# A GRU's start: weights fetched gate by gate, folded tiles fetched in one transfer, bias columns turned on TensorE

## The chip, the cores and the metric

One core of one Trainium2 chip. The metric is the device time of one execution, in microseconds; three runs of the kernel before gave 3067.95, 3068.08 and 3071.53, median 3068.08.

## The reference, cut to what matters

```python
def cell(h, x):                                   # h [64, 512], 64 time steps
    gi = x @ W_ih + b_ih
    gh = h @ W_hh + b_hh
    i_r, i_z, i_n = jnp.split(gi, 3, axis=-1)
    h_r, h_z, h_n = jnp.split(gh, 3, axis=-1)
    r = jax.nn.sigmoid(i_r + h_r)
    z = jax.nn.sigmoid(i_z + h_z)
    n = jnp.tanh(i_n + r * h_n)
    return (1.0 - z) * n + z * h

x = x + gru(initial_state=cond, inputs=x)         # x [64, 64, 512]
ada = (cond @ ada_w + ada_b)[:, None, :]          # six modulation vectors of 512
x = x + transformer_block(x, ada, qkv_w, ...)     # 16 heads of 128, MLP of 2048
```

All tensors are float32.

## The kernel before, in words

`gru_then_transformer` runs `recurrence` (L32 on, 705 us of the span) and then `transformer` (L449 on), which the change leaves alone. Between the two stands a DRAM tensor, `res_dram`, that holds x plus the GRU's output, and `gate_dram`, `adaT`, the modulation.

The recurrence takes 64 steps in 32 pairs. A state h of 64 rows by 512 is folded onto 128 partitions: partitions 0 to 63 hold columns 0 to 255, partitions 64 to 127 columns 256 to 511 (`fold(c)`, L117). All gate arithmetic works on such [128, 256] tiles. TensorE holds the order of work by hand:

- `turn_h(d)` (L354) transposes h in two pieces; ScalarE (`take_hT`, L224) and VectorE (L281) copy them to `hT`.
- `turn_x()` (L358) transposes the input of two steps, `x_pair` [128, 512] (step 2p on partitions 0 to 63, step 2p+1 on the rest), into `ps_xT`. ScalarE casts that to `xT_hi` in float32r (L229), VectorE subtracts to `xT_lo` (L286).
- `project_x(g, ks)` (L363) is the input product of gate g for a pair, three matmuls of 512 columns for each k chunk (hi·hi, hi·lo, lo·hi of x and the weights), 36 a pair. `project_h(g, s)` (L371) is the hidden product, in plain float32: 8 matmul calls, recorded as 16.
- A step is the hidden products R, N, Z; input products of the next pair; turn_h; more input products. On an even step `turn_x` for the next pair stands ahead of the hidden products.

ScalarE copies input products from PSUM (`take_gi`, four copies), runs the sigmoids and the tanh; VectorE adds, multiplies and makes h; GpSimd adds the biases to the input products (`add_bias`) and the residual (`add_res`, which waits for `x_res[d]`, for h and for the last store from `xh[d]`). SP stores `xh` and loads `x_res` and `x_pair` for later steps; every such tile goes as two transfers of 64 rows (L133, L156, L162), on SP's queue q1.

Ahead of the loop SP issues, in this order: h from `cond` (2 transfers), x_pair (2), `w_ih` in four transfers of 128 whole rows of 1536 columns (L141), `w_hh` in four (L143), `x_res` (4), and, once `w_ih` is split, `ada_w` in six of 1 MB (L149). ScalarE issues on its own queue, q10, twelve bias transfers, each a broadcast of 256 numbers to 64 partitions (L221), later x_pair of pair 1 (L247), and, after `take_gi(R, 0)`, `adab_col` (six transfers of 512 single elements, L253) and `adab_gate` (L256). ScalarE casts `w_ih` chunk by chunk to `wih_hi` (L250), VectorE subtracts to `wih_lo` (L307), TensorE multiplies all three gates for each chunk, waits for all of `w_hh` and enters the loop. `adab_col` and `adab_gate` are read in the last pair only (L292, L298).

Of the kernel before, what the change touches and what calls it, by code (L numbers as in the profile page):

```python
# [5 lines left out]
ALU = mybir.AluOpType  # L6
# [25 lines left out]
def recurrence(nc, x, cond, w_ih, w_hh, b_ih, b_hh, ada_w, ada_b, res_dram, gate_dram, adaT, ident):  # L32
# [15 lines left out]
    with ctx:  # L48
# [14 lines left out]
        gru_raw = raw[:, 0:KC * G3].rearrange("p (c n) -> p c n", n=G3)  # L63
# [3 lines left out]
        x_pair = sb("x_pair", [P, D])  # L67
# [13 lines left out]

        adab_col = sb("adab_col", [P, 6, KC])
# [11 lines left out]
        s_wraw = [sem(f"s_wraw{c}") for c in range(KC)]  # L94
        s_whh = sem("s_whh")
        s_whi, s_wlo = sem("s_whi"), sem("s_wlo")
        s_bias_in, s_bias, s_h0 = sem("s_bias_in"), sem("s_bias"), sem("s_h0")
        s_xpair, s_xres = sem("s_xpair"), [sem(f"s_xres{d}") for d in range(2)]
# [12 lines left out]
        s_adab, s_condT, s_gate_st = sem("s_adab"), sem("s_condT"), sem("s_gate_st")  # L111

# [15 lines left out]
        @block.sync  # L128
        def _(sp):
            def load_res(p, d):  # L130
                for c in range(2):
                    parts, cols = fold(c)
                    sp.dma_start(x_res[d][parts, :], x[:, 2 * p + d, cols]).then_inc(s_xres[d], 16)  # L133

            for c in range(2):
                parts, cols = fold(c)
                sp.dma_start(h[1][parts, :], cond[:, cols]).then_inc(s_h0, 16)
            for e in range(2):
                sp.dma_start(x_pair[e * B:(e + 1) * B, :], x[:, e, :]).then_inc(s_xpair, 16)
            for c in range(KC):  # L140
                sp.dma_start(gru_raw[:, c], w_ih[c * P:(c + 1) * P, :]).then_inc(s_wraw[c], 16)  # L141
            for c in range(KC):
                sp.dma_start(whh[:, c], w_hh[c * P:(c + 1) * P, :]).then_inc(s_whh, 16)  # L143
            for d in range(2):
                load_res(0, d)
            sp.wait_ge(s_whi, KC)
            sp.wait_ge(s_wlo, KC)
            for i in range(6):
                sp.dma_start(ada_raw[:, i], ada_w[:, i * D:(i + 1) * D].rearrange("(k p) n -> p k n", p=P))\  # L149
                    .then_inc(s_ada_raw, 16)  # L150
            for s in range(T):
                p, d = s // 2, s % 2
                sp.wait_ge(s_xh, s + 1)
                for c in range(2):
                    parts, cols = fold(c)
                    sp.dma_start(res_dram[:, s, cols], xh[d][parts, :]).then_inc(s_store[d], 16)  # L156
                if p + 1 < PAIRS:
                    load_res(p + 1, d)
                if d == 0 and p + 2 < PAIRS:
                    sp.wait_ge(s_xtr, p + 2)  # L160
                    for e in range(2):
                        sp.dma_start(x_pair[e * B:(e + 1) * B, :], x[:, 2 * (p + 2) + e, :]).then_inc(s_xpair, 16)  # L162
            sp.wait_ge(s_ada, 6)
            for i in range(2):
                sp.dma_start(gate_dram[i], gate_sb[i * B:(i + 1) * B, :]).then_inc(s_gate_st, 16)
            for d in range(2):
                sp.wait_ge(s_store[d], 32 * PAIRS)
            sp.wait_ge(s_gate_st, 32)

        @block.gpsimd  # L170
        def _(pool):
# [13 lines left out]
            def add_res(s):  # L185
                p, d = s // 2, s % 2
                pool.wait_ge(s_h, s + 1)
                pool.wait_ge(s_xres[d], 32 * (p + 1))
                wait(pool, s_store[d], 32 * p)
                nc.gpsimd.tensor_tensor(xh[d][:], x_res[d][:], h[d][:], ALU.add).then_inc(s_xh, 1)  # L190

            pool.wait_ge(s_bias, 2)
            pool.wait_ge(s_bias_in, 12 * 16)
# [22 lines left out]
        def _(act):  # L216
            for tile, b, g in ((bias_r, b_ih, R), (bias_r_hh, b_hh, R), (bias_n, b_ih, N), (bias_hn, b_hh, N),
                               (bias_z, b_ih, Z), (bias_z_hh, b_hh, Z)):
                for c in range(2):
                    first = COL[g] + c * HD  # L220
                    act.dma_start(tile[fold(c)[0], :], b[first:first + HD].partition_broadcast(B))\  # L221
                        .then_inc(s_bias_in, 16)
# [16 lines left out]

            take_hT(0)  # L240
# [3 lines left out]
            act.wait_ge(s_xtr, 1)  # L244
            take_xT()
            for e in range(2):
                act.dma_start(x_pair[e * B:(e + 1) * B, :], x[:, 2 + e, :]).then_inc(s_xpair, 16)  # L247
            for c in range(KC):
                act.wait_ge(s_wraw[c], 16)
                nc.scalar.copy(wih_hi[:, c, :], gru_raw[:, c]).then_inc(s_whi, 1)  # L250
            take_gi(R, 0)
            for i in range(6):
                act.dma_start(adab_col[:, i, :], ada_b[i * D:(i + 1) * D].rearrange("(k p) -> p k", p=P),  # L253
                              allow_slow_non_contiguous=True).then_inc(s_adab, 16)
            for i in range(2):
                act.dma_start(adab_gate[i * B:(i + 1) * B, :],  # L256
                              ada_b[(2 + 3 * i) * D:(3 + 3 * i) * D].partition_broadcast(B)).then_inc(s_adab, 16)
            for s in range(T):
                p, d = s // 2, s % 2
                if d == 0:  # L260
                    if p + 1 < PAIRS:
# [3 lines left out]
                    take_gi(N, p)  # L265
# [14 lines left out]
        def _(dve):  # L280
# [20 lines left out]
            take_hT(0)  # L301
            dve.wait_ge(s_xT_hi, 1)
            take_xT_lo()
            for c in range(KC):
                dve.wait_ge(s_wraw[c], 16)
                dve.wait_ge(s_whi, c + 1)
                nc.vector.tensor_tensor(wih_lo[:, c, :], gru_raw[:, c], wih_hi[:, c, :].bitcast(F32),  # L307
                                        ALU.subtract).then_inc(s_wlo, 1)
            dve.wait_ge(s_bias_in, 12 * 16)
            for bias, more in ((bias_r, bias_r_hh), (bias_z, bias_z_hh)):  # L310
                nc.vector.tensor_tensor(bias[:], bias[:], more[:], ALU.add).then_inc(s_bias, 1)
            for s in range(T):
                p, d = s // 2, s % 2
                old, new = h[1 - d], h[d]
                if d == 0 and p + 1 < PAIRS:
                    dve.wait_ge(s_xT_hi, p + 2)
                    take_xT_lo()
                dve.wait_ge(s_gate, 3 * s + 1)
                dve.wait_ge(s_gi[R], s + 1)
                nc.vector.tensor_tensor(ar[:], ps_gate[R][:, 0:HD], gi_r[p % 2][d][:], ALU.add).then_inc(s_ar, 1)  # L320
# [24 lines left out]
                if p == PAIRS - 1:  # L345
                    if d == 0:
                        dve.wait_ge(s_adab, 8 * 16)
# [5 lines left out]
        def _(pe):  # L353
# [4 lines left out]
            def turn_x():  # L358
                for k in range(KC):
                    last = nc.tensor.transpose(ps_xT[:, k * P:(k + 1) * P], x_pair[:, k * P:(k + 1) * P], ident[:])  # L360
# [10 lines left out]
            def project_h(g, s):  # L371

                for k in (0, 2, 1, 3):
                    if g == R and k < 2:
# [22 lines left out]
            pe.wait_ge(s_h0, 32)  # L397
            turn_h(1)
            pe.wait_ge(s_xpair, 32)
            turn_x()  # L400
            pe.wait_ge(s_xT_hi, 1)
            pe.wait_ge(s_xT_lo, 1)
            for k in range(KC):
                pe.wait_ge(s_whi, k + 1)
                pe.wait_ge(s_wlo, k + 1)
                for g in range(3):
                    project_x(g, [k])
            pe.wait_ge(s_condT, 2)
            pe.wait_ge(s_whh, 16 * KC)

            for s in range(T):
                p, d = s // 2, s % 2
                last = p == PAIRS - 1
                if d == 0 and not last:
                    pe.wait_ge(s_xpair, 32 * (p + 2))
                    pe.wait_ge(s_xT_lo, p + 1)
                    turn_x()
                for g in (R, N, Z):
# [840 lines left out]
```

## Time and profile before

| | |
|---|---|
| median of 3 runs | 3068.08 us |
| the profiled execution's own time | 3067.07 us |
| its span | 3065.2 us |
| mean granted clock of TensorE | 0.993 of full |
| TensorE / VectorE / ScalarE / GpSimd busy | 98% / 44% / 34% / 16% of the span |
| recurrence ends, transformer begins | about 705 us |

Times in the rows are microseconds from the span's start unless marked ns. PE is TensorE's matmuls, PEld its weight loads, DVE VectorE, ACT ScalarE, POOL GpSimd; SPq and ACTq are the DMA issues of SP and ScalarE. An engine's idle time ahead of a group stands in brackets with what ended it; "issue" means nothing that the profile shows.

### The profile page before, as it was taken

What the parts mean: (1) busy time and instruction counts of PE and PEld (TensorE: products, weight loads), DVE (VectorE), ACT (ScalarE), POOL (GpSimd) and SP (SyncE); (2) the same over time, 40 slices, a digit from 0 to 9 for tenths busy, and PEclk for the clock granted to TensorE, in tenths of its full rate; (3) what the DMA queues carried; (4) which work ended last, traced back from release to release, by engine and by line L of the source; (5) the groups of instructions that cost most, each with busy time, mean ns of one, the idle gap of its engine ahead of it and who ended that gap; (6) DMA issues with size and microseconds to landing.
All of it is one profiled execution on the core that took longest, in us unless ns stands there. A gap on an engine that the chain in (4) does not pass through costs nothing.

```text
span 3065.2 us, 49220 instructions
## 1 busy us (share of the span) xinstructions
PE 2994.4 (98%) x20496; PEld 2379.3 (78%) x20496; DVE 1350.3 (44%) x2124; ACT 1041.4 (34%) x1808; POOL 490.7 (16%) x681
## 2 busy tenths in 40 slices
PE   6999999995999999999999999999999999999999
PEld 4766667664888888878888888888888878888887
DVE  3443444434334464463345635434464363344633
ACT  3333334333323333342223433323333342333332
POOL 1322222221000121040002202100022040002302
PEclk9999999997999999999999999999999999999999
DMA  6111111114112133141122323211133141122321
GB/s 208 39 39 42 39 42 36 41 30 119 42 46 73 59 101 103 52 138 46 53 65 83 107 83 105 85 46 60 59 96 118 49 132 45 56 63 80 110 76 62
DMA packets 169020, 224.35 MB, mean 73 GB/s; under 512 B 25568, under 2 KB 100192, under 8 KB 168800
## 3 DMA queue, kind: packets, MB, share of 16 engines
q1 hardware_dynamic: 156128, 219.86, 23.1%
q10 hardware_dynamic: 12672, 1.36, 0.4%
q8 instruction: 162, 2.65, 0.4%
q14 instruction: 58, 0.48, 0.1%
HBM read 195.74 MB, written 25.43 MB: 72 GB/s over the span
## 4 chain that ended last, share of the span: by engine, by line
issue 38%; PE 33%; POOL 4%; DMA 2%; DVE 1%; SPq 0%; ACT 0%; POOLq 0%; DVEq 0%; ACTq 0%
PE ps_u L1133 30%; PE ps_pv L1221 1%; PE ps_s L1195 1%; POOL y L932 1%; DMA gt<-gate_dram 1%; POOL y L906 1%; DMA res_dram<-xr 1%; POOL y L935 0%; PE ps_pt L1204 0%; POOL rstd L920 0%; POOL y L909 0%; PE ps_ln L1230 0%; POOL xr L926 0%; DVE wv_lo L1029 0%; POOL veps L916 0%
## 5 line engine op out<-in xcount | busy, mean ns | idle before, releaser
L1133 PE MATMUL ps_u<-xnT_hi,wq_hi 128*128 128x512 f32 x768 | 308.9, 402 | 4.6 <-DVE xnT_lo L1122 4.6
L1133 PE MATMUL ps_u<-xnT_hi,wq_lo 128*128 128x512 f32 x768 | 300.7, 392 | 0.0
L1133 PE MATMUL ps_u<-xnT_lo,wq_hi 128*128 128x512 f32 x768 | 299.9, 390 | 0.0
L906 POOL TENSOR_TENSOR y<-y,gt 128x512 f32<-128x512 f32 x32 | 45.0, 1405 | 1355.1 <-DVE y L1083 1354.0
L1000 ACT CAST at_hi<-ps_pv 128x512 fp32r<-128x512 f32 x128 | 68.7, 589 | 546.9 <-PE ps_pv L1221 546.9
L1083 DVE TENSOR_TENSOR y<-ps_u,y 128x512 f32<-128x512 f32 x192 | 131.8, 688 | 229.7 <-PE ps_u L1133 229.7
L1133 PE MATMUL ps_u<-wo_hi,at_hi 128*128 128x512 f32 x576 | 224.9, 390 | 1.8 <-issue 1.8
L1133 PE MATMUL ps_u<-wo_lo,at_hi 128*128 128x512 f32 x576 | 224.1, 389 | 0.0
L1133 PE MATMUL ps_u<-wo_hi,at_lo 128*128 128x512 f32 x576 | 224.1, 389 | 0.0
L1133 PE MATMUL ps_u<-xnT_hi,wk_hi 128*128 128x512 f32 x512 | 205.9, 402 | 0.0
L1133 PE MATMUL ps_u<-wv_hi,xnT_hi 128*128 128x512 f32 x512 | 203.2, 397 | 1.3 <-DVE wv_lo L1029 1.3
L978 ACT ACTIVATE v<-ps_u,f1b 128x512 f32<-128x512 f32 x128 | 88.2, 689 | 334.5 <-PE ps_u L1133 334.5
L1133 PE MATMUL ps_u<-xnT_hi,wk_lo 128*128 128x512 f32 x512 | 200.5, 392 | 0.0
L1133 PE MATMUL ps_u<-wv_hi,xnT_lo 128*128 128x512 f32 x512 | 199.7, 390 | 0.0
L1133 PE MATMUL ps_u<-xnT_lo,wk_hi 128*128 128x512 f32 x512 | 199.4, 390 | 0.0
L1133 PE MATMUL ps_u<-wv_lo,xnT_hi 128*128 128x512 f32 x512 | 199.2, 389 | 0.0
L1038 DVE TENSOR_TENSOR v<-ps_u,bv 128x512 f32<-128x512 f32 x128 | 87.8, 689 | 204.3 <-PE ps_u L1133 192.7
L1133 PEld LDWEIGHTS ps_u<-xnT_hi,wq_hi 128*128 128x128 f32 x768 | 144.6, 188 | 36.8 <-DVE wk_lo L1029 5.0
L1133 PEld LDWEIGHTS ps_u<-xnT_hi,wq_lo 128*128 128x128 f32 x768 | 144.6, 188 | 31.7
L1133 PEld LDWEIGHTS ps_u<-xnT_lo,wq_hi 128*128 128x128 f32 x768 | 144.9, 189 | 28.2
L962 ACT ACTIVATE kT<-ps_u,qkvb 128x512 f32<-128x512 f32 x128 | 88.1, 688 | 207.9 <-PE ps_u L1133 207.9
L1029 DVE TENSOR_TENSOR wq_lo<-raw,wq_hi 128x1024 fp32r<-128x1024 f32 x64 | 81.5, 1274 | 175.0 <-ACT wq_hi L950 174.9
(172 smaller groups left out, 6343.6 us busy)
## 6 DMA issues: line engine op xcount, KB each, us to landing
raw<-in_L_cond_qkv_w_dram SPq DMA_DIRECT2D x120, 512.0 KB, 3.7
raw<-in_L_cond_ffn_w_dram SPq DMA_DIRECT2D x64, 512.0 KB, 3.6
raw<-in_L_cond_out_w_dram SPq DMA_DIRECT2D x40, 512.0 KB, 3.5
xr<-res_dram SPq DMA_DIRECT2D x64, 256.0 KB, 2.8
x_res<-in_x_dram SPq DMA_DIRECT2D x128, 64.0 KB, 2.3
res_dram<-xh SPq DMA_DIRECT2D x128, 64.0 KB, 2.0
gt<-gate_dram SPq DMA_DIRECT2D x64, 128.0 KB, 3.2
res_dram<-xr SPq DMA_DIRECT2D x32, 256.0 KB, 2.0
```

The lines of the kernel that those rows point to most:

```text
L906: nc.gpsimd.tensor_tensor(y[:, t, :], y[:, t, :], gt[n2 % 2][:], ALU.mult).then_inc(s_gated, 1)
L932: nc.gpsimd.tensor_tensor(y[:, t, :], y[:, t, :], kT[1][:, t % FIN, :], ALU.mult).then_inc(s_end_gated, 1)
L962: nc.scalar.activation((qT, kT)[w][i % 2][:, hd, :], bank(st)[:], ACT.Identity, bias=qkvb[:, w * H + q * HQ + hd:w * H + q * HQ + hd + 1]) ...
L978: nc.scalar.activation(v_sb[n % 2][:], bank(st)[:], ACT.Gelu, bias=bias)
L1000: nc.scalar.copy(to[:, :, s, :], ps_pv[s][:].rearrange("p (x t) -> p x t", t=T)).then_inc(s_at_hi, 1)
L1029: nc.vector.tensor_tensor(dst[1], raw[n % RAW][:].rearrange("p (k n) -> p k n", k=k), dst[0].bitcast(F32), ALU.subtract).then_inc(s_w_lo, 1)
L1038: nc.vector.tensor_tensor(v_sb[t % 2][:], bank(st)[:], bv[:], ALU.add).then_inc(s_dve_took, 1)
L1083: done_y = nc.vector.tensor_tensor(y[:, t, :], bank(st)[:], bias[:] if first else y[:, t, :], ALU.add)
L1133: last = nc.tensor.matmul(bank(st)[:], a(ha, k), w(hw, k), start=(k == 0 and i == 0), stop=(k == KC - 1 and i == 2))
L1195: last = nc.tensor.matmul(ps_s[e * T:(e + 1) * T, col:col + T], q_half[:, 2 * c + e, tok:tok + T], k_half[:, 2 * c + e, tok:tok + T], star ...
L1221: last = nc.tensor.matmul(ps_pv[s][half * T:(half + 1) * T, to], v_sb[i][keys, d:d + T], pT[keys, x:x + T], start=True, stop=True)
```

## The change: what it does, and the diff

- The `w_ih` and `w_hh` transfers are cut by gate (128 rows of 4 × 512 columns, 1 MB) in place of by chunk of rows; three each. SP's order becomes x_pair(0), w_ih R, h, w_ih N and Z, x_pair(1), w_hh R, N, Z, `adab_rows`, x_res, `adab_gate`, then `ada_w`.
- Casts and subtractions work on half a gate; the input product of pair 0 goes gate by gate; the hidden product of step 0 waits for its own gate's weights.
- h, x_pair, x_res, the store of xh and the bias tiles go as one transfer each, over 128 partitions, where there were two of 64. The DRAM side is a view with the fold (2) outermost, then 64 rows, then the columns.
- `x_pair` has two buffers with a semaphore each, and a pair is loaded one `turn_x` earlier.
- `ada_b` comes in as 24 rows of 128 and one transpose on TensorE (into `ps_gate_n`) and a VectorE copy make `adab_col`; the six transfers of single elements go. `adab_gate` moves from ScalarE's queue to SP's.
- In the loop, on even steps: TensorE does `turn_x` behind the hidden product R, ScalarE takes N's input product ahead of the cast to `xT_hi`, VectorE makes `ar` ahead of `xT_lo`. At the beginning x is turned ahead of h.

```diff
@@ -60,11 +60,11 @@
-        gru_raw = raw[:, 0:KC * G3].rearrange("p (c n) -> p c n", n=G3)
+        gru_raw = raw[:, 0:KC * G3].rearrange("p (g k n) -> p g k n", g=3, k=KC)
...
-        x_pair = sb("x_pair", [P, D])
+        x_pair = [sb(f"x_pair{i}", [P, D]) for i in range(2)]
@@ -79,6 +79,7 @@
+        adab_rows = sb("adab_rows", [6 * KC, P])
@@ -91,11 +92,11 @@
-        s_wraw = [sem(f"s_wraw{c}") for c in range(KC)]
-        s_whh = sem("s_whh")
+        s_wraw = [sem(f"s_wraw{g}") for g in "rnz"]
+        s_whh = [sem(f"s_whh_{g}") for g in "rnz"]
...
-        s_xpair, s_xres = sem("s_xpair"), [sem(f"s_xres{d}") for d in range(2)]
+        s_xpair, s_xres = ([sem(f"s_{n}{i}") for i in range(2)] for n in ("xpair", "xres"))
@@ -109,6 +110,7 @@
+        s_rows, s_rowsT, s_cols = sem("s_rows"), sem("s_rowsT"), sem("s_cols")
@@ -127,44 +129,52 @@
+            def folded(rows):
+                return rows.rearrange("b (c n) -> c b n", c=2)
+
...
-                for c in range(2):
-                    parts, cols = fold(c)
-                    sp.dma_start(x_res[d][parts, :], x[:, 2 * p + d, cols]).then_inc(s_xres[d], 16)
-
-            for c in range(2):
-                parts, cols = fold(c)
-                sp.dma_start(h[1][parts, :], cond[:, cols]).then_inc(s_h0, 16)
-            for e in range(2):
-                sp.dma_start(x_pair[e * B:(e + 1) * B, :], x[:, e, :]).then_inc(s_xpair, 16)
-            for c in range(KC):
-                sp.dma_start(gru_raw[:, c], w_ih[c * P:(c + 1) * P, :]).then_inc(s_wraw[c], 16)
-            for c in range(KC):
-                sp.dma_start(whh[:, c], w_hh[c * P:(c + 1) * P, :]).then_inc(s_whh, 16)
+                sp.dma_start(x_res[d][:], folded(x[:, 2 * p + d, :])).then_inc(s_xres[d], 16)
+
+            def load_pair(p):
+                sp.dma_start(x_pair[p % 2][:], x[:, 2 * p:2 * p + 2, :].rearrange("b e n -> e b n"))\
+                    .then_inc(s_xpair[p % 2], 16)
+
+            def gate_rows(w, g):
+                return w[:, COL[g]:COL[g] + D].rearrange("(k p) n -> p k n", p=P)
+
+            load_pair(0)
+            sp.dma_start(gru_raw[:, R], gate_rows(w_ih, R)).then_inc(s_wraw[R], 16)
+            sp.dma_start(h[1][:], folded(cond)).then_inc(s_h0, 16)
+            for g in (N, Z):
+                sp.dma_start(gru_raw[:, g], gate_rows(w_ih, g)).then_inc(s_wraw[g], 16)
+            load_pair(1)
+            for g in (R, N, Z):
+                sp.dma_start(whh[:, :, COL[g]:COL[g] + D], gate_rows(w_hh, g)).then_inc(s_whh[g], 16)
+            sp.dma_start(adab_rows[:], ada_b.rearrange("(r p) -> r p", p=P)).then_inc(s_rows, 16)
...
-            sp.wait_ge(s_whi, KC)
-            sp.wait_ge(s_wlo, KC)
+            for i in range(2):
+                sp.dma_start(adab_gate[i * B:(i + 1) * B, :],
+                             ada_b[(2 + 3 * i) * D:(3 + 3 * i) * D].partition_broadcast(B)).then_inc(s_adab, 16)
+            sp.wait_ge(s_whi, 6)
+            sp.wait_ge(s_wlo, 6)
...
-                for c in range(2):
-                    parts, cols = fold(c)
-                    sp.dma_start(res_dram[:, s, cols], xh[d][parts, :]).then_inc(s_store[d], 16)
+                sp.dma_start(folded(res_dram[:, s, :]), xh[d][:]).then_inc(s_store[d], 16)
...
-                    sp.wait_ge(s_xtr, p + 2)
-                    for e in range(2):
-                        sp.dma_start(x_pair[e * B:(e + 1) * B, :], x[:, 2 * (p + 2) + e, :]).then_inc(s_xpair, 16)
+                    sp.wait_ge(s_xtr, p + 1)
+                    load_pair(p + 2)
...
-                sp.wait_ge(s_store[d], 32 * PAIRS)
+                sp.wait_ge(s_store[d], 16 * PAIRS)
@@ -185,12 +195,12 @@
-                pool.wait_ge(s_xres[d], 32 * (p + 1))
-                wait(pool, s_store[d], 32 * p)
+                pool.wait_ge(s_xres[d], 16 * (p + 1))
+                wait(pool, s_store[d], 16 * p)
...
-            pool.wait_ge(s_bias_in, 12 * 16)
+            pool.wait_ge(s_bias_in, 6 * 16)
@@ -216,10 +226,8 @@
-                for c in range(2):
-                    first = COL[g] + c * HD
-                    act.dma_start(tile[fold(c)[0], :], b[first:first + HD].partition_broadcast(B))\
-                        .then_inc(s_bias_in, 16)
+                halves = b[COL[g]:COL[g] + D].rearrange("(c n) -> c n", c=2).unsqueeze(1).broadcast_to([2, B, HD])
+                act.dma_start(tile[:], halves).then_inc(s_bias_in, 16)
@@ -237,32 +245,26 @@
+            act.wait_ge(s_xtr, 1)
+            take_xT()
...
-            act.wait_ge(s_xtr, 1)
-            take_xT()
-            for e in range(2):
-                act.dma_start(x_pair[e * B:(e + 1) * B, :], x[:, 2 + e, :]).then_inc(s_xpair, 16)
-            for c in range(KC):
-                act.wait_ge(s_wraw[c], 16)
-                nc.scalar.copy(wih_hi[:, c, :], gru_raw[:, c]).then_inc(s_whi, 1)
+            for g in (R, N, Z):
+                act.wait_ge(s_wraw[g], 16)
+                for i in range(2):
+                    ks = slice(2 * i, 2 * i + 2)
+                    nc.scalar.copy(wih_hi[:, ks, COL[g]:COL[g] + D], gru_raw[:, g, ks]).then_inc(s_whi, 1)
...
-            for i in range(6):
-                act.dma_start(adab_col[:, i, :], ada_b[i * D:(i + 1) * D].rearrange("(k p) -> p k", p=P),
-                              allow_slow_non_contiguous=True).then_inc(s_adab, 16)
-            for i in range(2):
-                act.dma_start(adab_gate[i * B:(i + 1) * B, :],
-                              ada_b[(2 + 3 * i) * D:(3 + 3 * i) * D].partition_broadcast(B)).then_inc(s_adab, 16)
...
+                    take_gi(N, p)
...
-                    take_gi(N, p)
@@ -298,26 +300,28 @@
-            take_hT(0)
...
-            for c in range(KC):
-                dve.wait_ge(s_wraw[c], 16)
-                dve.wait_ge(s_whi, c + 1)
-                nc.vector.tensor_tensor(wih_lo[:, c, :], gru_raw[:, c], wih_hi[:, c, :].bitcast(F32),
-                                        ALU.subtract).then_inc(s_wlo, 1)
-            dve.wait_ge(s_bias_in, 12 * 16)
+            take_hT(0)
+            for n in range(6):
+                g, ks = n // 2, slice(2 * (n % 2), 2 * (n % 2) + 2)
+                dve.wait_ge(s_whi, n + 1)
+                lo, hi = (w[:, ks, COL[g]:COL[g] + D] for w in (wih_lo, wih_hi))
+                nc.vector.tensor_tensor(lo, gru_raw[:, g, ks], hi.bitcast(F32), ALU.subtract).then_inc(s_wlo, 1)
+            dve.wait_ge(s_bias_in, 6 * 16)
...
+            dve.wait_ge(s_rowsT, 1)
+            nc.vector.tensor_copy(adab_col[:].rearrange("p i k -> p (i k)"), ps_gate[N][:, 0:6 * KC]).then_inc(s_cols, 1)
...
+                dve.wait_ge(s_gate, 3 * s + 1)
+                dve.wait_ge(s_gi[R], s + 1)
+                nc.vector.tensor_tensor(ar[:], ps_gate[R][:, 0:HD], gi_r[p % 2][d][:], ALU.add).then_inc(s_ar, 1)
...
-                dve.wait_ge(s_gate, 3 * s + 1)
-                dve.wait_ge(s_gi[R], s + 1)
-                nc.vector.tensor_tensor(ar[:], ps_gate[R][:, 0:HD], gi_r[p % 2][d][:], ALU.add).then_inc(s_ar, 1)
@@ -344,7 +348,7 @@
-                        dve.wait_ge(s_adab, 8 * 16)
+                        dve.wait_ge(s_adab, 2 * 16)
@@ -355,9 +359,10 @@
-            def turn_x():
+            def turn_x(p):
+                pe.wait_ge(s_xpair[p % 2], 16 * (p // 2 + 1))
...
-                    last = nc.tensor.transpose(ps_xT[:, k * P:(k + 1) * P], x_pair[:, k * P:(k + 1) * P], ident[:])
+                    last = nc.tensor.transpose(ps_xT[:, k * P:(k + 1) * P], x_pair[p % 2][:, k * P:(k + 1) * P], ident[:])
@@ -371,6 +376,8 @@
+                    if s == 0 and k == 0:
+                        pe.wait_ge(s_whh[g], 16)
@@ -394,28 +401,29 @@
-            pe.wait_ge(s_h0, 32)
+            turn_x(0)
+            pe.wait_ge(s_h0, 16)
...
-            pe.wait_ge(s_xpair, 32)
-            turn_x()
...
-            for k in range(KC):
-                pe.wait_ge(s_whi, k + 1)
-                pe.wait_ge(s_wlo, k + 1)
-                for g in range(3):
-                    project_x(g, [k])
-            pe.wait_ge(s_condT, 2)
-            pe.wait_ge(s_whh, 16 * KC)
+            for n in range(6):
+                pe.wait_ge(s_whi, n + 1)
+                pe.wait_ge(s_wlo, n + 1)
+                project_x(n // 2, [2 * (n % 2), 2 * (n % 2) + 1])
+            pe.wait_ge(s_rows, 16)
+            nc.tensor.transpose(ps_gate[N][:, 0:6 * KC], adab_rows[:], ident[0:6 * KC, 0:6 * KC]).then_inc(s_rowsT, 1)
...
+                project_h(R, s)
...
-                    pe.wait_ge(s_xpair, 32 * (p + 2))
...
-                    turn_x()
-                for g in (R, N, Z):
+                    turn_x(p + 1)
+                if s == 0:
+                    pe.wait_ge(s_cols, 1)
+                    pe.wait_ge(s_condT, 2)
+                for g in (N, Z):
```

## Rows read from the trace of the kernel before

**Rows 1.** The page: span and TensorE's busy time.
```profile
span 3065.2 us, 49220 instructions
...
PE 2994.4 (98%) x20496; PEld 2379.3 (78%) x20496; DVE 1350.3 (44%) x2124; ACT 1041.4 (34%) x1808; POOL 490.7 (16%) x681
```

**Rows 2.** Windows: stretch, length, busy time by engine, PE clock, DMA share, GB/s.
```profile
0.00:28.20 28.20, 11.97 (x42) 8.99 (x42) 8.51 (x8) 9.72 (x13) 2.14 (x8) 1.00 0.90 303
28.20:48.16 19.96, 13.02 (x64) 8.39 (x64) 3.81 (x9) 5.95 (x13) 1.46 (x2) 0.74 0.99 302
...
68.40:648.00 579.60, 579.60 (x4005) 405.05 (x4005) 234.35 (x542) 219.88 (x598) 168.44 (x230) 1.00 0.15 40
```

**Rows 3.** Timeline of one pair of steps, 302 to 324 us: start, us, what.
```profile
302.77 0.60 PE L360 MATMUL ps_xT<-ident,x_pair 128*128 128x128 f32 x4
...
303.30 1.95 PE L378 MATMUL ps_gate_r<-whh,hT 128*64 128x256 f32 x16
...
305.08 1.90 PE L378 MATMUL ps_gate_n<-whh,hT 128*64 128x256 f32 x16
...
308.63 0.50 PE L366 MATMUL ps_gi_r<-wih_hi,xT_hi 128*128 128x512 f32 x1
...
311.49 0.27 PE L356 MATMUL ps_hT<-ident,h 128*128 128x128 f32 x1
...
311.73 1.11 SPq L156 DMA_DIRECT2D res_dram<-xh  x2
...
323.03 0.60 PE L360 MATMUL ps_xT<-ident,x_pair 128*128 128x128 f32 x4
```

**Rows 4.** Timeline of the front, 0 to 70 us.
```profile
15.58 0.77 PE L366 MATMUL ps_gi_r<-wih_hi,xT_hi 128*128 128x512 f32 x1 [7.87 <-DVE wih_lo L307]
...
17.71 1.47 ACT L250 CAST wih_hi<-raw 128x1536 fp32r<-128x1536 f32 x1 [0.81 <-DMA raw<-in_L_cond_W_ih_dram]
...
19.29 1.76 DVE L307 TENSOR_TENSOR wih_lo<-raw,wih_hi 128x1536 fp32r<-128x1536 f32 x1 [0.52 <-ACT wih_hi L250]
...
26.01 9.58 ACTq L253 DMA_DIRECT2D adab_col<-in_L_cond_ada_b_dram  x3
...
28.29 0.63 PE L360 MATMUL ps_xT<-ident,x_pair 128*128 128x128 f32 x4 [2.51 <-issue]
...
35.62 4.38 ACTq L256 DMA_DIRECT2D adab_gate<-in_L_cond_ada_b_dram  x2
40.11 0.58 ACT L229 CAST xT_hi<-ps_xT 128x512 fp32r<-128x512 f32 x1 [14.16 <-issue]
...
41.52 0.77 PE L366 MATMUL ps_gi_r<-wih_hi,xT_hi 128*128 128x512 f32 x1 [5.58 <-ACT xT_hi L229]
...
48.16 0.33 PE L356 MATMUL ps_hT<-ident,h 128*128 128x128 f32 x1 [1.27 <-DVE h L342]
...
68.45 0.27 PE L356 MATMUL ps_hT<-ident,h 128*128 128x128 f32 x1
```

**Rows 5.** DMA issues of the first 27 us: count, KB each, median us to landing.
```profile
whh<-in_L_cond_W_hh_dram SPq DMA_DIRECT2D x4, 768.0 KB, 16.9
...
h<-in_cond_dram SPq DMA_DIRECT2D x2, 64.0 KB, 2.4
```

**Rows 6.** DMA queue q1, 24 to 40 us: packets, MB, share of sixteen engines' time.
```profile
q1 hardware_dynamic: 2759, 5.44, 99.9%
```

**Rows 7.** DMA, 312.80 to 314.00 us (1.20): the two stores of a step.
```profile
q1 hardware_dynamic: 160, 0.13, 45.6%
```

**Rows 8.** DMA, 314.20 to 315.54 us (1.34): two x_res loads.
```profile
q1 hardware_dynamic: 160, 0.13, 36.4%
```

**Rows 9.** DMA, 315.54 to 317.20 us (1.66): two x_pair loads.
```profile
DMA packets 160, 0.26 MB, mean 158 GB/s; under 512 B 32, under 2 KB 32, under 8 KB 160
...
q1 hardware_dynamic: 160, 0.26, 55.2%
```

**Rows 10.** DMA, 10 to 16 us: packets and bytes of all queues.
```profile
DMA packets 715, 2.24 MB, mean 373 GB/s; under 512 B 112, under 2 KB 399, under 8 KB 715
```

## The prediction, made before the result was known

> **What bounds the kernel now.** I read the page first: TensorE is busy 98% of a span of 3065.2 us [rows 1]. That profiled execution took 3067.07 us by the clock of the runs, 1.87 around its span, and stands 1.0 us under the median of 3068.08; I add a change of the span to the median. I then cut the front of the span into stretches [rows 2]. From 48.16 us on TensorE never stops, at the full clock (mean 1.00, the 2.4 GHz level); before that it works 12.0 of 28.2 us and then 13.0 of 20.0, at a mean clock of 0.74. So up to 48.16 us, where the first state is turned, there are about 23 us of idle TensorE; behind it time can only be lost, unless matmuls go away, and none do. All of the change's gain is in the first 48 us, and its risk is there and in the 31 pairs of steps that follow, one per 20.26 us (302.77 to 323.03, [rows 3]).
>
> The timeline of the front [rows 4] shows two waits. The input product starts at 15.58, after 7.87 idle, on the first low half, and later TensorE idles 2.51 us up to the hidden product: the four `w_hh` transfers stand last among the weights and take a median 16.9 us to land [rows 5], and TensorE goes on at 28.29. Then ScalarE's own queue is busy issuing `adab_col` and `adab_gate`, from 26.01 at the latest to 40.0, and cannot cast `xT_hi` before 40.11; TensorE idles 5.58 before 41.52, comes back at the low clock, and idles another 1.27 for h.
>
> **Why ScalarE sits in those issues** bears on what follows. Three `adab_col` transfers take 9.58 us to issue, 3.2 each. Each is 512 elements of 4 bytes, 32 for each of 16 DMA engines, while the engines also carry `ada_w`. In that stretch [rows 6] the engines are full: 5.44 MB on q1 in 16 us is 21 GB/s for each, some 96 ns per 2 KB row. 32 × (96 + 9) is 3.4: it looks as if the two queues take turns packet by packet, and as if an issue blocks once an engine has a hundred or so of its queue's packets waiting. A queue costs its issuer what its fullest engine needs.
>
> **Part by part.**
> - *adab_col as rows, adab_gate moved to SP.* Removes 14.0 us of issue and more (26.01 to 40.0) from ScalarE. One 12 KB transfer, one transposing matmul and one copy (0.3 us each, as a turn of h or hT) come in; TensorE waits for the rows, which stand behind all of `w_hh` on SP's queue, so the first hidden product starts when everything of both weights has landed, as now.
> - *Gate by gate.* Six casts and subtractions of 2 × 512 columns replace four of 1536, at 1.47 and 1.76 [rows 4]: the same columns, 5.9 and 7.0 us in total, hidden behind the loads. The first product can start earlier; with `w_hh` landing last, that alone buys nothing.
> - *Order in the loop.* turn_x behind the R product, xT_lo behind ar, the N copies ahead of the cast. In steady state ps_gate_r is done, ar and r_t follow, and N's product of 1.7 us covers the cast; I take 0, bounds 0 and one transpose's time for a changeover more per pair, 0.13 (four in 0.53, 302.77 to 303.30 [rows 3]), so 0 to +4.
> - *New waits.* VectorE waits for the turned rows ahead of its loop, with ar of step 0 queued behind; TensorE waits for that copy ahead of N's product of step 0. Both follow the rows by under 1 us, while R's product (2.8 cold) runs: nothing, and 1 us if it were bare. SP waits for one turn_x less before it loads a pair.
> - *Fewer transfers.* Every 128 KB half pair and 64 KB fold becomes one transfer over 128 partitions. SP's issues halve (1.1 to 1.2 us for two now), off the path. What it does to the DMA engines is the unknown of this case. Today each of these has 64 rows as its outermost dimension, and the trace shows 16 packets under 512 B (its completions) per transfer, 32 for two [rows 7 to 9]: all sixteen engines share each. The new ones (x_pair, x_res, h, the store, the six biases) are written with an outermost dimension of 2. No row shows such a transfer. Bounds: shared by sixteen, as now, or only by two. I take two: in all rows the count of completions fits equal shares of the outermost dimension (64 or 128 rows, sixteen ways), and two entries can be shared only two ways; the weights keep 128 rows outermost. That is a reading of rows that never test it, hence a chance well short of sure.
>
> The Trainium skill ("DMA: Bandwidth & Descriptors", the section on why a DMA increments its semaphore by 16) says that a hardware-queue transfer uses the largest number up to 16 that divides the slowest dimension of both sides, on the lowest-numbered engines. By it all of these would sit on the same two engines, and the sum would be the one below, not rival 1's. No run shows it yet.
>
> **The price of two engines.** A packet costs, from bursts: store 0.456 × 1.20 × 16 / 128 = 68 ns per KB row, x_res 0.364 × 1.34 × 16 / 128 = 61, x_pair 0.552 × 1.66 × 16 / 128 = 115 per 2 KB row [rows 7 to 9]. These hold each engine's first latencies. A full queue gives 23.3 GB/s for each engine (2.24 MB in 6 us [rows 10]), 44 and 88 ns. A busy pair of engines is nearest to the full queue: I take 45 and 88.
>
> Packets that each of the two must pass, in SP's order and with ScalarE's interleaved. Up to the last of `w_hh`: x_pair(0) and (1) 2 × 64, six weights 6 × 32, so 320 of 2 KB; h 64 and six biases 6 × 64, so 448 of 1 KB. 320 × 0.088 + 448 × 0.045 = 48.3, from about 2.1 us (h, issued at 0.73, lands 2.4 later, [rows 5]): 50.5 instead of 28. ScalarE, stuck in its bias issues until a hundred of its packets are left (50.5 - 100 × 0.133, near 37), casts until 43, and TensorE ends its input product about 52, the same time. The first step then takes what it takes now without the stall: turn and hidden product 7.65 (28.29 to 41.52 - 5.58 = 35.94, [rows 4]), input product 2.86 (308.63 to 311.49, [rows 3]), 10.5 cold, less warm, with h's chain as long: turn_h(0) about 61.5, 13 us late.
>
> Then the second debt. On the same engines wait two x_res (128 rows of 1 KB), adab_gate (8), six `ada_w` (192 of 2 KB), and behind them the store of step 0, x_res and x_pair(2), 64 each. Total 584 × 0.088 + 704 × 0.045 + 2.1 = 85.2 us until x_pair(2) lands. TensorE wants it in step 2 at 61.5 + 10.15 (a step: half of 48.16 to 68.45) + 3.4 (six input matmuls 1.6, R's product 1.8) = 75. It idles 10 us, returns at the low clock (+2 us, as the doubled spacing in [rows 4] over some 4 us), and needs 7 to turn_h(2): 94.3, against 68.45 now [rows 4]. **Sum: +26 us.**
>
> Steady state under two engines: per pair two stores, two x_res, one x_pair. Full-queue values give 128 × 0.045 × 2 + 64 × 0.088 = 17.2 us, burst values 23.9, against 20.26. The latency is tighter: store issued at 311.73, data some 1.1 later, then 2.9 + 2.9 + 5.6 = 11.4 gives x_pair landed at 324.2; the next turn_x, now behind R's product of 1.8, wants it at 323.03 + 1.8 = 324.8 [rows 3]. Hidden by 0.6 us. By the burst values it would be 3.7 late, each pair. I take 0. End of the recurrence and the transformer: unchanged.
>
> **Forecast: 3068.1 + 26 = 3094 us.** Its own range: 3082 to 3118.
>
> **Rivals.**
> 1. *Shared by sixteen* (the other side). Then the loads only start sooner: about 7.9 MB up to the rows at 350 GB/s (342 to 373: 5.44 MB in 16 us, 2.24 in 6, [rows 6, 10]) is 22.5 us from 2.1, with the landing some 25.5 instead of 28, and the first step takes 10.5 to 10.8: turn_h(0) at 36.3 against 48.16, **-12, 3056 us** (bounds 3052 to 3062 with the loop's 0 to 4). For it: nothing here shows fewer than sixteen engines. Against: nothing here has an outer dimension of two. The point that decides is whether a folded transfer takes under 1 us of engines or 3.
> 2. *The pair loop starves.* If packets on two engines cost more than 50 ns per KB, x_pair comes late in every pair: at 1 us per pair, 30 pairs, +30 on top: **3124 us**. For it: the 68 ns of stores; against: that is sixteen engines writing at once.
> 3. *Two engines, but x_pair(2) is not late* (`ada_w` passes otherwise): only the 13 us stay, 3081; if the biases drain ahead and h's chain waits less, down to 3072. For it: the order in which the six `ada_w` are issued against the two engines' backlog is not shown; against: one queue has kept its order so far.
>
> **Chances.** Forecast 0.54, rival 2 0.13, rival 3 0.07 (a third of it within no change), rival 1 0.26 (0.23 faster, 0.03 same). A difference of 0.2%, 6.1 us, is about what a measurement tells from none. Faster 0.23, same 0.06, slower 0.71. The range must take in rival 1's middle: 3054 to 3118.
>
> **What would show it.** Right: in the list of DMA issues x_pair and x_res with over 5 us to landing where the stores and loads of 64 rows take 2 to 3, biases landing near 50; completion packets two per folded transfer; ScalarE's casts of wih_hi near 40; TensorE idle at turn_x(2) near 75 to 85, and no idle in later pairs. Wrong: the landings unchanged and turn_h(0) at about 36 (rival 1); a wait at each turn_x up to 650 us (rival 2). The forecast fails also if a slow engine does not hold up the queue's other transfers.

## The result, and the profile after

The changed kernel takes 3123.32 us (median of 4, 3122.83 to 3125.33) against 3068.81 (median of 4): ratio 1.0177, 95% interval 1.016 to 1.0195, slower by 54.5 us. The profiled execution has a span of 3121.0 us, 55.8 more than before [rows 1].

The page after: the engines' busy time, the DMA packets, and the three list entries of the folded transfers (count, KB each).

```profile
PE 3006.8 (96%) x20497; PEld 2374.9 (76%) x20497; DVE 1351.8 (43%) x2127; ACT 1034.7 (33%) x1810; POOL 498.7 (16%) x681
...
DMA packets 162893, 224.32 MB, mean 72 GB/s; under 512 B 17370, under 2 KB 92018, under 8 KB 162674
...
x_pair<-in_x_dram SPq DMA_DIRECT2D x32, 256.0 KB
x_res<-in_x_dram SPq DMA_DIRECT2D x64, 128.0 KB
res_dram<-xh SPq DMA_DIRECT2D x64, 128.0 KB
```

The folded transfers have no time to landing in this list, so their ends are read from who waits for them. The timeline of the front shows this (start, us, what, idle time before and what ended it):

```profile
12.55 1.09 PE L365 MATMUL ps_xT<-ident,x_pair 128*128 128x128 f32 x4 [12.55 <-DMA x_pair<-in_x_dram]
...
21.53 7.71 ACTq L230 DMA_DIRECT2D bias_z_hh<-in_L_cond_b_hh_dram  x1
...
22.75 0.47 PE L360 MATMUL ps_hT<-ident,h 128*128 128x128 f32 x1 [9.11 <-DMA h<-in_cond_dram]
...
32.27 5.78 ACT L258 CAST wih_hi<-raw 128x1024 fp32r<-128x1024 f32 x6
...
51.71 0.29 PE L414 MATMUL ps_gate_n<-ident,adab_rows 24*128 24x24 f32 x1 [6.22 <-DMA adab_rows<-in_L_cond_ada_b_dram]
51.93 3.68 PE L385 MATMUL ps_gate_r<-whh,hT 128*64 128x256 f32 x16
...
63.23 0.33 PE L360 MATMUL ps_hT<-ident,h 128*128 128x128 f32 x1
...
86.55 1.09 PE L365 MATMUL ps_xT<-ident,x_pair 128*128 128x128 f32 x4 [9.70 <-DMA x_pair<-in_x_dram]
...
95.69 0.27 PE L360 MATMUL ps_hT<-ident,h 128*128 128x128 f32 x1
```

The turn of the first state stands at 63.23 instead of 48.16, the third at 95.69 instead of 68.45 [rows 4]. That is +27.2 us, and the rows show where: TensorE waits for x, for h, for the rows behind all of w_hh, and 9.70 us for x_pair(2). ScalarE is held in its bias issues until 29.2 us.

A transfer has landed when the last of its DMA engines is done, and the semaphore records of this trace show how far apart the engines are. Of the last `w_hh` transfer fourteen engines are done by 39.27 us, the other two at 51.16 and 51.48. Of `adab_rows` ten are done by 42.11, the other two at 51.37 and 51.66. So the two engines with the folded transfers hold up the weights and the rows too, by 9.6 to 12.2 us.

Windows, before and after, from the third turn of h to the turn of step 60 (stretch, length, busy times, PE clock, DMA share, GB/s); first the kernel before, then the changed one:

```profile
68.45:655.82 587.37, 587.37 (x4062) 410.42 (x4060) 238.69 (x551) 224.20 (x609) 170.38 (x233) 1.00 0.15 40
```

```profile
95.69:709.41 613.72, 597.70 (x4061) 405.69 (x4060) 238.69 (x551) 217.91 (x609) 177.27 (x232) 1.00 0.12 38
```

The same 29 pairs take 26.35 us longer, 0.91 each (21.16 against 20.25), at the full clock in both. 27.2 + 26.35 = 53.6 of the 55.8 us. The other 2.2 lie behind the last turn of h (683.65 before, 737.24 changed), where nothing was changed: from there to the end the kernel before takes 2381.6 us and the changed one 2383.8, and the kernels of the experiments lie between 2381.2 and 2384.0 whatever was edited.

The waits of TensorE in 96 to 709 us (us in total, times, longest), and one pair's timeline:

```profile
PE ps_xT L365 <- DMA x_pair<-in_x_dram: 16.0, 29, 0.6
```

```profile
307.36 0.52 SPq L167 DMA_DIRECT2D res_dram<-xh  x1
...
308.93 0.54 SPq L139 DMA_DIRECT2D x_pair<-in_x_dram  x1
...
318.79 1.95 PE L385 MATMUL ps_gate_r<-whh,hT 128*64 128x256 f32 x16
...
321.26 0.63 PE L365 MATMUL ps_xT<-ident,x_pair 128*128 128x128 f32 x4 [0.52 <-DMA x_pair<-in_x_dram]
321.82 1.95 PE L385 MATMUL ps_gate_n<-whh,hT 128*64 128x256 f32 x16
```

Every one of these pairs waits, 16.0 us in all, only 0.55 each. The other 0.36 of the 0.91 is no wait: it needed an experiment.

The DMA rows answer to [rows 7 to 9]. One stretch each for the store of a step (308.50 to 312.96, 4.46 us), its x_res (312.98 to 315.68, 2.70) and its x_pair (315.66 to 320.80, 5.14):

```profile
DMA packets 132, 0.14 MB, mean 31 GB/s; under 512 B 2, under 2 KB 131, under 8 KB 131
```

```profile
DMA packets 130, 0.13 MB, mean 49 GB/s; under 512 B 2, under 2 KB 128, under 8 KB 130
...
q1 hardware_dynamic: 130, 0.13, 13.8%
```

```profile
q1 hardware_dynamic: 133, 0.26, 13.2%
```

A folded transfer leaves two completion packets where each half left sixteen, and the queue fills 13.8% and 13.2% of sixteen engines, 2.2 and 2.1 of them, from the stretch's first to its last microsecond: two engines, back to back. The cost is now measured and not bounded. x_pair: 5.14 us for 64 rows of 2 KB on each, 80 ns. x_res: 2.70 for 64 of 1 KB, 42 ns. The store: 4.46 for 64, 70 ns.

### The profile page after: what moved, and what is told of

Its sections match the earlier page's. It is cut to its first block, busy times and chain, and to the rows that moved or that the text cites. A ratio compares the mean times of both kernels' runs of the same rounds, so it can differ in the third digit from the quotient of the medians.

```text
span 3121.0 us, 49052 instructions
## 1 busy us (share of the span) xinstructions
PE 3006.8 (96%) x20497; PEld 2374.9 (76%) x20497; DVE 1351.8 (43%) x2127; ACT 1034.7 (33%) x1810; POOL 498.7 (16%) x681
## 4 chain that ended last, share of the span: by engine, by line
issue 65%; POOL 7%; DMA 2%; PE 1%; SPq 0%; POOLq 0%; DVE 0%; ACT 0%; DVEq 0%
POOL y L940 2%; PE ps_u L1141 1%; DMA gt<-gate_dram 1%; POOL y L914 1%; DMA res_dram<-xr 1%; POOL y L917 1%; POOL xr L934 1%; POOL rstd L928 1%; POOL y L943 1%; POOL veps L924 0%; POOL shift_by L931 0%; POOL less_mean L925 0%; SPq L830 0%; SPq L842 0%; DMA xr<-res_dram 0%
## 5 line engine op out<-in xcount | busy, mean ns | idle before, releaser
L1141 PEld LDWEIGHTS ps_u<-xnT_hi,wq_lo 128*128 128x128 f32 x768 | 144.7, 188 | 31.7
```

Of the source, the lines that this page charges most:

```text
L1141: last = nc.tensor.matmul(bank(st)[:], a(ha, k), w(hw, k), start=(k == 0 and i == 0), stop=(k == KC - 1 and i == 2))
```

## The experiments

All times are medians, the ratio is against the kernel before, measured beside it. "Split" means two transfers of 64 rows, as before.

| kernel | us | ratio (95%) | turn_h, step 0 | a pair |
|---|---|---|---|---|
| e1: all split | 3070.30 | 1.0004 (0.9994 to 1.0013) | 40.05 | 20.58 |
| e2: front split | 3091.94 | 1.0075 (1.0060 to 1.0090) | 36.58 | 21.16 |
| e3: loop split | 3094.59 | 1.0084 (1.0069 to 1.0100) | 63.17 | 20.58 |
| e4: x_pair in the loop split | 3103.00 | 1.0110 (1.0095 to 1.0126) | 66.30 | 20.58 |
| e5: store split | 3103.39 | 1.0112 (1.0098 to 1.0126) | 64.43 | 20.58 |
| e6: all split, old order | 3059.60 | 0.9968 (0.9955 to 0.9981) | 41.06 | 20.25 |
| e9: before, with rows | 3058.15 | 0.9964 (0.9952 to 0.9977) | 39.50 | 20.25 |
| e10: e6, rows early | 3058.72 | 0.9967 (0.9955 to 0.9979) | 34.70 | 20.25 |
| e11: before, all folded | 3210.61 | 1.0462 (1.0448 to 1.0477) | 79.89 | 24.2 (mean) |
| e12: x_pair issued first | 3102.41 | 1.0110 (1.0094 to 1.0125) | 65.83 | 20.58 |
| e13: e10, x_pair(2) early | 3053.71 | 0.9949 (0.9937 to 0.9962) | 33.18 | 20.25 |
| e14: x_pair in column halves | 3131.90 | 1.0204 (1.0189 to 1.0220) | 65.02 | 21.47 |

A pair is the distance of two turn_x near 510 to 540 us; for e11, whose pairs differ, it is the mean of the 29 from 94.65 to 795.47 us.

**e1, every transfer split again.**

```diff
-sp.dma_start(x_pair[p % 2][:], x[:, 2 * p:2 * p + 2, :].rearrange("b e n -> e b n"))\
-    .then_inc(s_xpair[p % 2], 16)
+for e in range(2):
+    sp.dma_start(x_pair[p % 2][e * B:(e + 1) * B, :], x[:, 2 * p + e, :])\
+        .then_inc(s_xpair[p % 2], 16)
```

and the same for h, x_res, the store and the biases, with the waits' counts doubled.

> The changed kernel with every folded transfer (h, x_pair, x_res, store, biases) sent as two of 64 rows again; all else as changed. Theory A (transfers with an outer dimension of 2 sit on two DMA engines, and that is all of the loss): the front gains as in rival 1 of the prediction, turn_h(0) near 36 us, pairs at 20.26 us, about 3056 us. Theory B (the new order of turn_x, copies and ar in the loop lengthens a pair by 0.9 us, the transfers cost only the front): front gains, pairs stay at 21.15, about 3083 us.

3070.30 us: neither. The 53 us go, so the folded transfers are the whole loss; but the pairs stay at 20.58 where A said 20.26, and the front gains 8.1 us where A said 12. One pair of e1, without any wait, shows the rest of the loop's loss:

```profile
504.29 0.40 PE L384 MATMUL ps_gi_z<-wih_hi,xT_lo 128*128 128x512 f32 x1
...
504.62 1.95 PE L398 MATMUL ps_gate_r<-whh,hT 128*64 128x256 f32 x16
...
506.50 0.66 PE L378 MATMUL ps_xT<-ident,x_pair 128*128 128x128 f32 x4
...
507.08 1.95 PE L398 MATMUL ps_gate_n<-whh,hT 128*64 128x256 f32 x16
...
508.86 1.90 PE L398 MATMUL ps_gate_z<-whh,hT 128*64 128x256 f32 x16
```

R's product takes 1.88 from start to turn_x's start instead of 1.78, turn_x 0.58 instead of 0.53 [rows 3], N's 1.78 (to 508.86) instead of 1.72. And R follows the last input matmul by 0.33 us, where in the kernel before turn_x follows it by 0.23:

```profile
302.54 0.39 PE L366 MATMUL ps_gi_z<-wih_hi,xT_lo 128*128 128x512 f32 x1
```

0.10 + 0.10 + 0.05 + 0.06 = 0.31 of the 0.32: on TensorE the turn between two hidden products costs more than the turn ahead of them.

**e2 and e3, one side split.** The edit is e1's for p < 2, h and the biases (e2), or for the rest (e3).

> Only the transfers ahead of the loop (h, pairs 0 and 1, first x_res, biases) in two halves of 64 rows; x_pair from pair 2 on, x_res and the stores stay folded. Both theories: turn_h(0) near 36 us and pairs at 21.15 us. A adds that x_pair(2) waits on two engines behind ada_w, a store and x_res, some 4 us: 3085 to 3092 us. B: 3083 us.

> The reverse: the front stays folded, x_pair from pair 2 on, x_res and stores go as two of 64 rows. A: turn_h(0) stays at 63 us (+15), x_pair(2) needs only 4 rows of each engine behind ada_w and comes at 73 to 76, in time or 1 us late, pairs at 20.26: about 3084 us. B: pairs stay at 21.15, about 3110 us.

e2 came out at 3091.94, by A's range, e3 at 3094.59 where A said 3084 (it left out the 0.32 a pair, 10 us) and B 3110. In e2 TensorE waits 5.41 us for x_pair(2), which stands behind ada_w, in e3 1.36, in the changed kernel 9.70. Over e1, the folded loop costs 21.6 us (e2) and the folded front 24.3 (e3). Together that is 45.9 of the 53; the other 7 come only when both are folded, and x_pair(2), which is later with both, is 3 of them.

**e4, e5, e12: is it bytes or order?** e4 splits x_pair in the loop alone, e5 the store alone. e12 keeps all folded and moves the load:

```diff
+                if d == 0 and p + 2 < PAIRS:
+                    sp.wait_ge(s_xtr, p + 1)
+                    load_pair(p + 2)
                 sp.wait_ge(s_xh, s + 1)
                 sp.dma_start(folded(res_dram[:, s, :]), xh[d][:]).then_inc(s_store[d], 16)
                 if p + 1 < PAIRS:
                     load_res(p + 1, d)
-                if d == 0 and p + 2 < PAIRS:
-                    sp.wait_ge(s_xtr, p + 1)
-                    load_pair(p + 2)
```

> Only x_pair from pair 2 on in two halves; x_res, stores and the front stay folded. A: two engines carry store 4.4 us, x_res 2.7 and x_pair's share 0.7, so x_pair lands some 4.5 us before it is wanted: pairs at 20.26 us, turn_h(0) at 63, x_pair(2) near 80 instead of 86 (wanted at 77): 3085 to 3089 us. B: pairs stay at 21.15: 3112 us or more.

> The changed kernel with the stores alone as two of 64 rows. The store took 4.4 us of the two engines ahead of x_res and x_pair. Shared by sixteen it takes 0.6: x_pair lands 3.5 us sooner, no wait, pairs at 20.58; x_pair(2) near 82: 3123.3 - 28 x 0.57 - 4 = 3103 us. If the loads are what counts: pairs above 20.9, 3113 us or more.

> The changed kernel, all folded, but in the loop SP issues x_pair ahead of the store and x_res of the same step. The two engines have the same work per pair (4.4 + 2.7 us twice, 5.1 once: 19.3 us). If only the queue's order makes x_pair late: no wait at turn_x from pair 3 on, pairs at 20.58 us as in e1, and x_pair(2) some 7 us sooner (near 79): 3123.3 - 28 x 0.57 - 6 to 8 = 3099 to 3102 us. If two engines can't carry the loop's bytes: pairs stay near 21.15, 3115 us or more.

All three have pairs of 20.58 and no wait at turn_x from pair 3 on, e12 with every byte still on two engines: 3102.41, the upper end of its expectation. Its queue from 503.0 to 524.6 us:

```profile
q1 hardware_dynamic: 676, 0.84, 11.5%
```

That is 1.84 of sixteen engines. So two engines carry the loop's 19.5 us (2 × 4.46 + 2 × 2.70 + 5.14) per pair of 20.58; what was late was x_pair behind a store and x_res, 12.3 us on the one queue. e4 took 3103.00, 14 us more than its expectation: the forgotten 0.32 a pair is 10 of it, its first turn of h came 3 us later than the changed kernel's (66.30), and TensorE waited 4.50 us for x_pair(2) where 3 were expected. e12 has the changed kernel's front word for word, and its first turn of h is late by 2.6 us as well (65.83), so the edit of e4 is not what made its front later; what did was not found. e5 met its 3103, but x_pair(2) came at 85.36 and not near 82.

**e14, two transfers, still an outer dimension of 2.**

```diff
-sp.dma_start(x_pair[p % 2][:], x[:, 2 * p:2 * p + 2, :].rearrange("b e n -> e b n"))\
-    .then_inc(s_xpair[p % 2], 16)
+for cols in (slice(0, HD), slice(HD, D)):
+    sp.dma_start(x_pair[p % 2][:, cols], x[:, 2 * p:2 * p + 2, cols].rearrange("b e n -> e b n"))\
+        .then_inc(s_xpair[p % 2], 16)
```

> The changed kernel with x_pair in two transfers of half the columns, each still with an outer dimension of 2. If two engines are the cause and not the number of transfers: the same bytes in 128 packets of 1 KB at 42.5 ns instead of 64 of 2 KB at 80, 0.3 us later in each pair: pairs 21.45, 3123.3 + 10 = 3133 us. If it is one transfer against two that matters: pairs at 20.6, about 3100 us.

3131.90, pairs of 21.47: the shape and not the number of transfers. Two transfers of 128 rows are worse than one (3123.32); two of 64 rows (e4) leave no wait in the loop.

**e6, the loop's order alone.** e1 with turn_x ahead of the R product, the cast ahead of N's copies, xT_lo ahead of ar.

> e1_all_split with the loop's order of before (turn_x ahead of the R product, xT_hi's cast ahead of N's copies, xT_lo ahead of ar); front as changed. e1 had pairs of 20.58 us against 20.26 and turn_h(0) at 40.05 against 48.16. If the order alone makes the 0.32 us: pairs back to 20.26, about 3070.3 - 31 x 0.32 = 3060.5 us. If something else does (the new buffers, the semaphores): 3070 us again.

3059.60 and 20.25: the order is the 0.32 us, 10.7 us in all, and e6 is 9.4 us faster than the kernel before. e6 turns back three moves at once. That turn_x's place is what counts, and not ScalarE's or VectorE's order, is argued from the rows of e1 above, where TensorE waits for neither; it was not tried alone.

**e9, e10, e13: where the front's gain is.** e9 adds to the kernel before the rows, their transpose and copy, and adab_gate on SP. e10 is e6 with `adab_rows` issued behind h. e13 adds this to e10, and drops the load of x_pair(2) from the loop:

```diff
+            sp.wait_ge(s_xtr, 1)
+            load_pair(2)
             sp.wait_ge(s_whi, 6)
             sp.wait_ge(s_wlo, 6)
             (six ada_w transfers)
```

> The kernel before with one part of the change: ada_b as 24 rows, one transpose, one copy; adab_gate on SP's queue. If ScalarE's 14 us of issues are what makes TensorE idle 5.6 and then 1.3 us at 41 to 48 us: turn_h(0) near 39.5 (28.3 + 10.5, and up to 1 us for the rows), 3059 to 3061 us. If the wait only moves to another (the rows landing late, gi_n's copies): 3065 us or more.

> e6 with adab_rows issued ahead of w_ih N, so that step 0 waits for each gate's own w_hh alone and no longer for rows behind all of it. In e1 TensorE idled 4.26 us for the rows (25.0 to 29.27). w_hh R is 2 MB earlier than the last, about 5.5 us at 370 GB/s: R's product could start at 25 and N and Z would find their weights or wait for them to 29: 1.5 to 4 us under e6, 3056.5 to 3059 us. If w_hh lands together on all three: as e6.

> e10 with x_pair(2) issued ahead of ada_w. In e10 turn_h(0) was at 34.70, but x_pair(2), behind 6 MB of ada_w, held TensorE 2.98 us at 49.42, so that it ended beside e6. Without that wait: 3 us less than e10, 3055 to 3056 us, the fastest of all. If store, x_res or a clock drop take its place: 3058 us again.

e9 took 3058.15, 1 us under its expectation: this one part is worth all that e6 has. ScalarE's cast of the second x, at 40.11 behind its DMA issues in the kernel before [rows 4], now follows turn_x at once:

```profile
29.75 0.59 ACT L236 CAST xT_hi<-ps_xT 128x512 fp32r<-128x512 f32 x1 [3.62 <-PE ps_xT L363]
```

TensorE then waits for no engine up to the first turn of h, at 39.50. e10's first turn of h is 6.4 us sooner than e6's, and its time is not told apart from it: at 49.42 turn_x waits 2.98 us for x_pair(2) behind ada_w. With that load issued first (e13):

```profile
33.18 0.32 PE L375 MATMUL ps_hT<-ident,h 128*128 128x128 f32 x1
...
43.14 0.27 PE L375 MATMUL ps_hT<-ident,h 128*128 128x128 f32 x1
44.74 0.60 PE L380 MATMUL ps_xT<-ident,x_pair 128*128 128x128 f32 x4
```

there is no wait, and 3053.71 us is the fastest of all: ratio 0.9949 (0.9937 to 0.9962), 16 us under the kernel before. It is 5.0 us under e10, where 3 were expected: the wait is 2.98 of them, and the first turn of h came 1.5 us sooner (33.18 for 34.70).

**e11, folding alone, in the kernel before.**

> The kernel before with one part of the change: h, x_pair, x_res, stores and biases as one transfer each with an outer dimension of 2; order, buffers and weights as before. If two engines carry them and the queue's order decides: x_pair lands some 14.1 us after turn_h of an even step (13.6 measured in the changed kernel, and 0.5 to turn_x), wanted at 11.5, so 2.6 us late in each pair, pairs near 22.85 us, and the front late by 10 to 25 us: 3068.5 + 75 + 10 to 25 = 3155 to 3170 us. If folding hurts only together with the rest of the change: under 3100 us.

3210.61 us, slower than the range by 40. Each pair waits about as long as expected (2.1 to 3.1 us for 2.6), and that idle time costs more than itself:

```profile
526.91 1.11 PE L352 MATMUL ps_xT<-ident,x_pair 128*128 128x128 f32 x4 [2.93 <-DMA x_pair<-in_x_dram]
```

Four windows of it: the 4.1 us behind this wait, two whole pairs, and the loop (the last three columns: PE clock, DMA share, GB/s):

```profile
526.90:531.00 4.10, 4.09 (x19) 2.44 (x21) 0.69 (x1) 1.95 (x5) 0.72 (x1) 0.50 0.14 48
```

```profile
383.04:407.39 24.35, 22.01 (x140) 14.80 (x141) 8.22 (x19) 7.74 (x21) 5.85 (x8) 0.93 0.10 34
407.39:430.23 22.84, 20.50 (x140) 14.08 (x140) 8.24 (x19) 7.74 (x21) 5.87 (x8) 1.00 0.11 35
```

```profile
120.00:760.00 640.00, 577.79 (x3707) 388.66 (x3702) 218.29 (x504) 206.84 (x562) 155.85 (x213) 0.94 0.10 33
```

Four transposes take 1.11 instead of 0.60 us: for 4 us behind the wait the granted clock is at 0.50, its lower level (1.2 GHz), and the loop's mean is 0.94. TensorE stands still for the same 2.34 us in each of the two whole pairs. At the full clock the pair takes 22.84 us, which is the 22.85 that was expected; at a mean clock of 0.93 TensorE is busy 1.5 us longer. Seven of the 29 pairs take 22.8 us and the others 24.3 to 25.6. Their mean is 24.17, and 29 times what that is over 22.84 makes 39 us. The front adds 31.7 us (79.89 against 48.16), where 10 to 25 were expected; that h, x_pair and six biases there share the two engines with weights in rows of 6 KB is a likely reason, and it was not tried alone.

## Why the prediction was right and wrong, point by point

The time was 5 us above the range's upper end, and 29 above the forecast. The step that failed is the steady state under two engines: "Hidden by 0.6 us ... I take 0". It has two terms, and both were mis-sized.

- *The latency of x_pair in the loop.* Forecast 11.4 us for store, x_res and x_pair at 45 and 88 ns; measured 12.3 (4.46 + 2.70 + 5.14), because the store costs 70 ns a row on two engines, about what it costs on sixteen. The loads were over-priced (42 and 80 ns). The prediction had the store's 68 ns from [rows 7] and took the rows' nearest case to be a full queue of loads, with the reason that sixteen engines were writing at once. That reason is refuted. Counted from turn_h, the forecast has x_pair landed at 12.7 us (311.49 to 324.2) and wanted at 13.3. In the changed kernel it landed at 13.64 (307.16 to 320.80), turn_x started 0.46 later still (the semaphore has the landing at 321.11), a term that was left out, and without the wait it would have started at 13.58. So 0.6 us of slack less 0.9 and 0.5, plus 0.3, is the 0.5 us of wait. The loop lost 0.55 us a pair to it, 16.0 us in all.
- *The loop's order.* "I take 0, bounds 0 and one transpose's time", 0.13 a pair. It is 0.32 to 0.34 (e1 against e6), 2.5 times the upper bound, 10 us in all. Moving turn_x from between an input product and a hidden product to between two hidden products made the start of R and R's, turn_x's and N's stretches longer, by 0.10, 0.10, 0.05 and 0.06 in e1.
- *Two engines for an outer dimension of 2* was right: two completion packets, 2.1 engines busy, and e14, which took 3131.90 where two engines would make 3133. The rule of the Trainium skill ("DMA: Bandwidth & Descriptors", why a DMA increments its semaphore by 16) agrees with the trace: two, the largest number that divides 2 and 128. A second case of it is the 24 rows of `adab_rows`: twelve is the largest number up to 16 that divides 24, and the semaphore records of the changed kernel have twelve landings for this transfer.
- *The front* was right in place and size: +27.2 us for a forecast of +26. x_pair(2) was wanted at 76.85 for a forecast of 75, and turn_x had it at 86.55 (forecast 85.2 to land); turn_h(2) 95.69 for 94.3. The first turn of h came at 63.23 for 61.5; the rows landed by 51.7 for 50.5. ScalarE's bias issues ended at 29.2 and not near 37, its casts at 38 and not 43, and TensorE's input product at 45.5 and not 52: the last bias landed at 50.3, so by the forecast's own 133 ns for a packet of each queue some 160 packets were left and not a hundred. It decided nothing, as TensorE then waited 6.22 us for the rows.
- *Rival 1* was put too low in time. With sixteen engines the changed kernel takes 3070.30 (e1), no change, not 3056: the order takes 10 us back, and the front gains 8.1, not 12, since TensorE had the rows at 29.27 where 25.5 was expected. Why they are later was not settled. In 8 to 14 us e1 moved 300 GB/s against 371 before, with weights in rows of 2 KB in place of 6. But e9, whose weights still come in rows of 6 KB, had the rows at 28.92, so the size of these rows explains little of it.
- *Rival 2* came within 1 us of the time (3124 for 3123.32), and that is luck. A wait in each pair did come, but at 0.55 us and not 1. The rest was the order, which the prediction bounded at 4 us. Its condition, over 50 ns per KB, holds for the store (70) and not for the loads (42 and 40).
- *ScalarE's issues* as the cause of the idle time at 41 us: shown by e9, in which the issues and this idle time go together.
- The signs: no idle in later pairs was the sign of being right, and a wait at each turn_x that of rival 2. The second came, in 29 pairs. The chances gave 0.71 to slower, which came, and 0.13 to the wait in each pair; the order's cost had no chance of its own.

## What to carry to other kernels

Look at the outermost dimension of every transfer before you join two: one transfer over 128 partitions whose DRAM side begins with a 2 runs on two engines and is busy there for 2.7 to 5.1 us, where two transfers of 64 rows are through in 1.2 to 1.7 us [rows 7 to 9]. A load also waits for everything that was issued ahead of it on its queue: in e12, where only the needed load goes first, 21 us come back, and in e13, where it goes ahead of 6 MB of weights that nobody wants for 600 us, 5 us, 3 of them the wait itself. And a reordering that costs nothing on paper is to be priced by measurement where it repeats 31 times: 0.3 us a pair became 10 us.

## What the runs showed of the hardware that was not expected

- A store row of 1 KB costs an engine about the same whether two or sixteen engines write: 70 ns (4.46 us for 64 on each of two) and 68 in [rows 7]. A load row of 1 KB costs 42 on two engines.
- In the changed kernel one transfer's engines finish up to 12 us apart: fourteen of the last `w_hh` transfer's by 39.27 us, the last two at 51.16 and 51.48.
- TensorE's clock after a short wait: with 0.55 us of idle time in each pair the mean granted clock stayed at 1.00 (changed kernel, 95.69 to 709.41), with 2.1 to 3.1 us in each pair it was 0.94 (e11), and the 4.1 us behind the wait shown ran at 0.50. A pair of 22.84 us with 2.34 us of wait stayed at 1.00 all the same.
- A pair with its four transposes between two hidden products takes 0.33 us more than with them between an input product and a hidden product (20.58 in e1, 20.25 in e6), with nothing waited for.
